# Projections three batches ahead of the scores, with four sets of stacked operands

### Which function is being tuned?

```python
Qn = layernorm(Q, g_pre, b_pre); Kn = layernorm(K, g_pre, b_pre)
q = (Qn @ Wq.T).reshape(B, LQ, H, DH_Q)
k = (Kn @ Wk.T).reshape(B, LK, H, DH_Q)
v = (V @ Wv.T).reshape(B, LK, H, DH_V)
L = clip(einsum('bqhd,bkhd->bhqk', q, k) / TEMP, -10000.0, 10000.0)
O = einsum('bhqk,bkhd->bqhd', softmax(L), v)
O = layernorm(O, g_ln, b_ln)
O = O + gelu(O @ Wo.T)
x = x + tanh(g_xattn) * O          # Q is layernorm(x), K and V are the context
# the block behind it, on h = layernorm(x): h + shared MLP(h) + the two best of 16 experts,
# each with at most 500 rows; x = x + tanh(g_ffn) * that
```

### What does the change do?

Projections run for batch t+3 in step t instead of t+2, and normalisation for t+4 instead of t+3; the pipeline starts a step earlier, and `k_stacked`, `q_stacked` and `v` have four buffers instead of three. The maxima stay one batch ahead. `q_stacked` is no longer cleared, and ones are set only in the last 32 partitions of `k_stacked`. Gelu writes over its input, so the two gelu buffers and the wait for them are gone. The order of work within a step stays.

```diff
 
 
 def lead_gelu(nc, act, m, c):
-    if c > 1:
-        act.wait_ge(m.x1_done, c - 1)
-    nc.scalar.activation(m.ge[c % 2][:, :, :], batches(m.proj, c), ACT.Gelu).then_inc(m.gelu_done, 1)
+    nc.scalar.activation(batches(m.proj, c), batches(m.proj, c), ACT.Gelu).then_inc(m.gelu_done, 1)
 
 
 def lead_statistics(nc, dve, m, c):
 
     s = c % 2
     dve.wait_ge(m.gelu_done, c + 1)
-    nc.vector.scalar_tensor_tensor(batches(m.x, c), m.ge[s][:, :, :], m.tanh[0:LQ, 0:1],
+    nc.vector.scalar_tensor_tensor(batches(m.x, c), batches(m.proj, c), m.tanh[0:LQ, 0:1],
                                    batches(m.x, c), ALU.mult, ALU.add).then_inc(m.x1_done, 1)
     dve.wait_ge(m.x1_done, c + 1)
     nc.vector.memset(m.h_carrier[:, 0:1], 0.0)
...
 
 
 
-    PER = [("zT", 2), ("nT0", 2), ("nT1", 2), ("OT", -1), ("mT1", 0), ("Q", 2), ("K0", 2),
-           ("K1", 2), ("V0", 2), ("V12", 2), ("mT0", 1), ("oT", -1), ("OP", -1)]
+    PER = [("zT", 3), ("nT0", 3), ("nT1", 3), ("OT", -1), ("mT1", 0), ("Q", 3), ("K0", 3),
+           ("K1", 3), ("V0", 3), ("V12", 3), ("mT0", 1), ("oT", -1), ("OP", -1)]
     NR = 3
-    order = [(name, t + ahead) for t in range(-2, B + 1) for name, ahead in PER if 0 <= t + ahead < B]
+    order = [(name, t + ahead) for t in range(-3, B + 1) for name, ahead in PER if 0 <= t + ahead < B]
     place = {item: i for i, item in enumerate(order)}
     with ExitStack() as ctx:
         def sb(name, shape, dt=F32):
...
         k_rows = [nc.dram_tensor(f"k_rows{s}", (128, 2 * KH * LK), BF16, kind="Internal").ap() for s in range(2)]
 
 
-        kt = several(3, "k_stacked", [128, HP, LK], BF16)
-        qt = several(3, "q_stacked", [128, HP, 2, LQ], BF16)
-
-        v = several(3, "v", [128, KT, H, 2 * DH])
+        kt = several(4, "k_stacked", [128, HP, LK], BF16)
+        qt = several(4, "q_stacked", [128, HP, 2, LQ], BF16)
+
+        v = several(4, "v", [128, KT, H, 2 * DH])
 
         mx = pair("score_max", [LQ, H])
         mxn = pair("minus_max", [LQ, H])
...
                                  ).then_inc(k_kept[s], 16)
 
                 def stack_q(b):
-                    s, w = b % 2, b % 3
+                    s, w = b % 2, b % 4
                     sp.wait_ge(q_kept[s], 16 * (b // 2 + 1))
-                    if b > 2:
-                        sp.wait_ge(scores_done, 6 * (b - 2))
+                    if b > 3:
+                        sp.wait_ge(scores_done, 6 * (b - 3))
                     src = q_rows[s].rearrange("(g p) (l c) -> l p g c", g=4, l=2)
                     for c in range(2):
                         sp.dma_start(qt[w][32 * c:32 * c + 32, :, :, :].rearrange("p (g k) i q -> p g (k i q)", k=KH),
...
                                  src[1]).then_inc(qt_loaded[w], 16)
 
                 def stack_k(b):
-                    s, w = b % 2, b % 3
+                    s, w = b % 2, b % 4
                     sp.wait_ge(k_kept[s], 16 * (b // 2 + 1))
                     src = k_rows[s].rearrange("(g p) (l c) -> l p g c", g=4, l=2)
                     for c in range(3):
                         sp.dma_start(kt[w][32 * c:32 * c + 32, :, :].rearrange("p (g k) t -> p g (k t)", k=KH),
                                      src[c % 2]).then_inc(kt_loaded[w], 16)
 
-                sp.wait_ge(kt_ones, 3)
-                sp.wait_ge(qt_cleared, 3)
-                for t in range(-2, B):
-                    if has(t + 4):
-
-                        sp.wait_ge(norm_done, t + 3)
-                        load_ctx(sp, ins, m, t + 4, t % 2)
-                    if has(t + 2):
-                        keep_q(t + 2)
-                        keep_k(t + 2)
-                        stack_q(t + 2)
-                        stack_k(t + 2)
+                sp.wait_ge(kt_ones, 4)
+                for t in range(-3, B):
+                    if has(t + 5):
+
+                        sp.wait_ge(norm_done, t + 4)
+                        load_ctx(sp, ins, m, t + 5, (t + 5) % 2)
+                    if has(t + 3):
+                        keep_q(t + 3)
+                        keep_k(t + 3)
+                        stack_q(t + 3)
+                        stack_k(t + 3)
                     if t % 2 == 0 and has(t):
                         zero_rows(t // 2)
                     if t == B - 2:
...
                         max_rows(t, 1)
                     if has(t - 1):
                         o_rstd(t - 1)
-                    if has(t + 2):
-                        q_pairs(t + 2)
                     if has(t + 3):
-                        rstd_and_shift(t + 3)
+                        q_pairs(t + 3)
+                    if has(t + 4):
+                        rstd_and_shift(t + 4)
                     if t == B:
                         lead_rstd(nc, pool, m, 0)
                     if has(t - 1):
...
                     if has(t + 1):
                         if has(t - 1):
                             pool.wait_ge(ol_done, t)
-                        elif has(t + 2):
-                            pool.wait_ge(qd_done, 2 * (t + 2) + 2)
+                        elif has(t + 3):
+                            pool.wait_ge(qd_done, 2 * (t + 3) + 2)
                         max_rows(t + 1, 0)
                     if t == B:
                         lead_rstd(nc, pool, m, 1)
                     if has(t - 1):
                         add_to_x(t - 1)
 
-                for s in range(3):
-                    nc.gpsimd.memset(qt[s][:, :, :, :], 0.0).then_inc(qt_cleared, 1)
-                    nc.gpsimd.memset(kt[s][:, :, :], 1.0).then_inc(kt_ones, 1)
-                for s in range(3):
+                for s in range(4):
+                    nc.gpsimd.memset(kt[s][MAX, :, :], 1.0).then_inc(kt_ones, 1)
+                pool.wait_ge(kt_ones, 4)
+                for s in range(4):
                     for t in range(KT):
                         last = nc.gpsimd.memset(v[s][:, t, :, DH:2 * DH], 1.0)
                 last.then_inc(ones_set, 1)
-                for t in range(-3, B + 1):
+                for t in range(-4, B + 1):
                     step(t)
 
             @block.vector
...
                     if o:
                         take_sums(t - 1)
                     if p:
-                        affine_x(t + 2)
+                        affine_x(t + 3)
                     if x:
                         maximum(t + 1, 0)
                     if s:
...
                     project_o(t - 1)
 
                 def step(t, clips):
-                    p, x, s, o = has(t + 2), has(t + 1), has(t), has(t - 1)
+                    p, x, s, o = has(t + 3), has(t + 1), has(t), has(t - 1)
                     if t == B - 1:
                         last_scores(t, clips)
                         return
                     if x:
                         scores_for_max(t + 1, 0, clips)
                     if p:
-                        transpose_x(t + 2)
-                        transpose_ctx("nT0", t + 2, norm[t % 2], 0)
+                        transpose_x(t + 3)
+                        transpose_ctx("nT0", t + 3, norm[(t + 3) % 2], 0)
                     if s:
                         score_unit(t, 0, clips)
                     if x:
                         scores_for_max(t + 1, 1, clips)
                     if p:
-                        transpose_ctx("nT1", t + 2, norm[t % 2], 1)
+                        transpose_ctx("nT1", t + 3, norm[(t + 3) % 2], 1)
                     if o:
                         transpose_o(t - 1)
                     if x:
```

More of the change, by code:

```diff
@@ L379, in attention @@
         mrow_done = sem("minus_max_rows_done")
-        qt_cleared, kt_ones = sem("q_stacked_cleared"), sem("k_stacked_ones_set")
+        kt_ones = sem("k_stacked_ones_set")
         q_kept = [sem(f"q_rows_written{s}") for s in range(2)]
         k_kept = [sem(f"k_rows_written{s}") for s in range(2)]
-        qt_loaded = [sem(f"q_stacked{s}") for s in range(3)]
-        kt_loaded = [sem(f"k_stacked{s}") for s in range(3)]
+        qt_loaded = [sem(f"q_stacked{s}") for s in range(4)]
+        kt_loaded = [sem(f"k_stacked{s}") for s in range(4)]
         raw_done = sem("raw_scores_done")
@@ L541, in max_rows @@
                     nc.gpsimd.tensor_tensor(
-                        qt[b % 3][MAX, slots(k), :, :], mT[MAX, :].unsqueeze(1).to_broadcast([32, HH, LQ])
+                        qt[b % 4][MAX, slots(k), :, :], mT[MAX, :].unsqueeze(1).to_broadcast([32, HH, LQ])
                         .rearrange("p (g i) q -> p g i q", i=2),
@@ L734, in step @@
                 def step(t, clips):
-                    n, p, x, s, o = has(t + 3), has(t + 2), has(t + 1), has(t), has(t - 1)
+                    n, p, x, s, o = has(t + 4), has(t + 3), has(t + 1), has(t), has(t - 1)
                     clips = clips and s
@@ L761, in step @@
                     if n:
-                        statistics(t + 3, [0, 1])
+                        statistics(t + 4, [0, 1])
                     if clips:
@@ L767, in step @@
                     if p:
```

(55 more changed lines are left out.)

### What does the profiler show before the change?

One profiled execution on the slowest core, in us unless ns is written; L12 is line 12 of the kernel. 1 busy time (PEld: TensorE's weight loads), 2 busy tenths in 40 slices (PEclk: granted clock), 3 DMA queues, 4 the chain that ended last, 5 costly groups with the idle time before them and its releaser, 6 DMA issues. The chain is left out here.

```text
span 1154.6 us, 20937 instructions
## 1 busy us (share of the span) xinstructions
PE 990.3 (86%) x7428; PEld 685.7 (59%) x7428; DVE 619.1 (54%) x1890; ACT 510.9 (44%) x934; POOL 578.6 (50%) x874
## 2 busy tenths in 40 slices
PE   2478899889889898988988985799989999999994
PEld 1355666666566666766666763466655666556662
DVE  4256767666567675766766765588851222122221
ACT  0235565656557455555555655566621111111110
POOL 3334555546446364554553645165570545565555
PEclk8689999989889899889988999599999999999998
DMA  6224342433423434234234240222113344556522
GB/s 183 76 71 136 91 125 84 128 92 88 120 82 96 113 89 120 81 105 108 85 105 106 76 142 18 77 69 66 37 52 107 79 114 107 116 117 133 130 58 20
DMA packets 100829, 109.75 MB, mean 95 GB/s; under 512 B 32488, under 2 KB 87680, under 8 KB 100730
## 3 DMA queue, kind: packets, MB, share of 16 engines
q1 hardware_dynamic: 68576, 99.79, 30.8%
q0 software_dynamic: 30720, 7.92, 4.9%
q10 hardware_dynamic: 1434, 0.75, 0.3%
HBM read 70.60 MB, written 44.71 MB: 100 GB/s over the span
## 5 line engine op out<-in xcount | busy, mean ns | idle before, releaser
L691 DVE TENSOR_REDUCE score_max<-max_ring 100x1 f32<-100x361 f32 x512 | 268.1, 528 | 131.6 <-PE max_ring L1018 131.0
L1018 PE MATMUL max_ring<-k_stacked,q_stacked 96*100 96x361 bf16 x512 | 177.3, 348 | 85.8 <-DMA k_stacked<-k_rows 81.4
L541 POOL TENSOR_TENSOR q_stacked<-minus_max_T,quarter_rows_bf 32x800 bf16<-32x800 bf16 x64 | 97.1, 1517 | 287.0 <-ACT minus_max_T L882 287.0
L844 ACT ACTIVATE probs<-scores 121x800 f32<-121x800 f32 x189 | 158.2, 837 | 42.6 <-PE scores L1039 41.1
L1703 POOL DMA_INDIRECT out<-y,output_row x64 | 126.7, 1980 | 26.1 <-issue 26.1
L1018 PEld LDWEIGHTS max_ring<-k_stacked,q_stacked 96*100 96x100 bf16 x512 | 67.2, 131 | 121.5 <-issue 107.0
L1787 ACT ACTIVATE expert_silu<-gate_psum 128x500 f32<-128x500 f32 (+1 forms) x48 | 28.1, 586 | 209.9 <-PE up_psum L1740 209.9
L1817 DVE TENSOR_TENSOR hidden<-expert_silu,up_psum 128x500 f32<-128x500 f32 (+1 forms) x48 | 32.3, 674 | 154.8 <-ACT expert_silu L1787 154.8
L1067 PE MATMUL sum_bank<-probs,v 120*32 120x100 f32 (+1 forms) x3072 | 109.8, 262 | 4.1 <-ACT probs L844 3.8
L1039 PE MATMUL scores<-q_stacked,k_stacked 128*121 128x200 bf16 x756 | 106.7, 266 | 0.0
L1067 PEld LDWEIGHTS sum_bank<-probs,v 120*32 120x32 f32 (+1 forms) x3072 | 65.8, 112 | 62.2 <-ACT probs L844 35.3
(11 more groups left out here) (206 smaller groups left out, 1780.7 us busy)
## 6 DMA issues: line engine op xcount, KB each, us to landing
k_stacked<-k_rows SPq DMA_DIRECT2D x96, 180.5 KB, 3.4
k_rows<-k_hi_and_lo SPq DMA_DIRECT2D x32, 361.0 KB, 3.1
ctx_raw<-in_ctx SPq DMA_DIRECT2D x32, 360.0 KB
q_stacked<-q_of_pairs_rows SPq DMA_DIRECT2D x96, 100.0 KB, 2.7
expert_rows_weighted<-zeros SPq DMA_DIRECT2D x16, 503.9 KB
rows<-expert_rows_weighted SPq DMA_DIRECT2D x16, 503.9 KB
q_of_pairs_rows<-q_of_pairs SPq DMA_DIRECT2D x32, 200.0 KB, 1.9
expert_gate<-in_w_gate SPq DMA_DIRECT2D x16, 352.0 KB, 5.9
```

What stands on the lines that cost most here:

```text
L541: nc.gpsimd.tensor_tensor(qt[b % 3][MAX, slots(k), :, :], mT[MAX, :].unsqueeze(1).to_broadcast([32, HH, LQ]) .rearrange("p (g i) q -> p g ...
L691: nc.vector.reduce_max(mx[b % 2][:, h:h + 1], mring[h % 2][0:LQ, 0:LK], axis=X).then_inc(max_emptied[h % 2], 1)
L844: nc.scalar.activation(probs[u % 2][0:KN[u % KT], :, :].rearrange("p (c h) q -> p c (h q)", c=2), score_banks(b, u)[0:KN[u % KT], :, 0:4 * ...
L1018: nc.tensor.matmul(mring[i][0:LQ, 0:LK], qt[b % 3][ALL, 2 * g + k, i, :], kt[b % 3][ALL, 2 * g + k, :], start=True, stop=True).then_inc(ma ...
```

### How long did it take before?

| | |
|---|---|
| time, median of 3 runs | 1166.56 us (1165.63 to 1168.68) |
| profiled execution: time, span | 1156.28 us, 1154.6 us |
| mean granted clock of TensorE | 0.926 |
| busy, whole span: PE, DVE, POOL, ACT | 86%, 54%, 50%, 44% |
| attention steps | from 53.9 us to about 712 us |
| VectorE, sums copied out (L696) | 0.56 us |
| VectorE, affine of x (L648), both halves | 0.67 us |
| VectorE, one maximum (L691) | 0.53 us |
| VectorE, minus maximum (L678) and its spreading (L685) | 0.16 us, 0.17 us |

### What happened to the run time?

The kernel now needs 10.0% less time.

The kernel after takes 1051.22 us (median of 4 runs, 1050.05 to 1055.07), the kernel before beside it 1167.62 us (1165.63 to 1172.3): a ratio of 0.9004, 95% interval [0.8967, 0.904], or 116.4 us less. The profiled execution of after took 1051.6 us with a span of 1049.9 us. That of before, with 1156.28 us, is faster than the runs that the median was taken from; the two traces differ by 1154.6 - 1049.9 = 104.7 us.

A forecast was written before the change was run, and what follows sets the result against it. TensorE was taken to set the attention stage's pace, its only large wait being for the key-stacking copies. 1166.6 - 74 (waits) - 40 (clock) + 16 (seam) = 1068.6 us; predicted 1068 us, range 1046 to 1092.

The forecast's parts named there:

- the clock: TensorE in the attention steps: without the waits most dips vanish, some 25 of 30 steps gain 1.6 us, 40 us.
- The waits: TensorE's waits for the copies stacking a batch's keys, 81.4 us: nearly all go except the first, leaving 74 us gain.
- The price at the seam: Between steps: VectorE's 2.1 us before TensorE may transpose the maxima arrives about 0.5 us late, 16 us in 30 steps.
- The fill: Pipeline start: another projection-only step replaces the first wait, 7.06 us; no gain counted, start-up fills cost about the same.
- The other side: Whole attention stage: TensorE, busy throughout, gets a lower clock and the wait moves; about 1175 us, chance of slower 0.03.

### Why was the prediction right, and where its terms were off?

**The main cause.** TensorE sets the pace of the attention steps, and before the change it stood idle at the start of nearly every one until the keys' way through DRAM and back was over: 81.4 us in 31 waits, 2.4 us in a steady step. With the projections a step earlier the same copies, still 3.4 us to landing, end long before they are wanted, and no wait for them is left. With everything else of the change in place but the copies of the keys held back, so that TensorE waited 3.1 us a step again, the kernel took 1206.6 us instead of 1051.2 us; the earlier projections bring nothing without the earlier keys. With the other edits alone, gelu in place and the smaller clears, it took 1169.8 us against 1176.1 us (ratio 0.998, interval 0.994 to 1.002), which is no difference.

**The second half of the gain, the clock.** The prediction said that the waits also lower TensorE's clock and that this would end with them, worth 40 us: 25 dips, that is stretches at 1.2 GHz behind a wait, of 1.6 us each. The mechanism held. In the steady steps the granted clock rose from 0.93 to 1.00. The two traces give 39.0 us for it, but made up otherwise: 22 dips in 28 steps, 19 of 1.6 us and three of 2.85 us. That the product came so close is partly luck. That the idleness is the cause, and not the load, was shown by giving TensorE four products of no use to do in each wait: the keys' way was not shortened, 0.9 us a step of idle time was left, yet the clock was 1.00 in the mean, with one dip, and the kernel went from 1174.6 to 1126.1 us (ratio 0.962, interval 0.954 to 0.970). The Trainium skill, page "TensorE: Matmul & The Clock Gate", section "HAM oscillation — how this bites in real kernels", describes this pattern in a kernel with few rows: it waits for a DMA between its bursts of matmuls and begins each burst with a halved clock. The trace of the kernel before agrees for most steps: behind waits over 1.5 us, 22 of 24 began with one (the two steps that fill the pipeline left out).

**The waits.** The prediction took 74 us, all but the first wait, the filling of the pipeline. The trace gives 66.1 us in 28 steps and 6.84 and 1.37 us at the ends, 74.3 us, and all of it went. One more wait at the same place, 3.25 us ahead of the step at 95.86 us, is put down to "issue" by the profile and was in no term; it went too.

**The price at the seam.** The prediction said that VectorE's work at the turn of a step, hidden by the wait until then, would delay TensorE by 0.5 us, 16 us in all (0.5 us in 30 steps is 15 us). It is 0.42 us a step, 11.6 us in 28 steps, and only partly where it was said to be: the wait that the profile shows, 0.2 us, is for the affine of x, which holds the PSUM bank of the next transpose, and a slip of 0.16 us of the weight load is put down to the small steps behind the maximum. The maxima were named and the bank was not.

**The fill.** The prediction took the start as even, with one more projection step in place of the first wait, 7.06 us. That step costs 8.9 us (50.54 to 59.45 us), and the first step with products for the maxima begins 5.2 us later (its transposes of x at 59.45 instead of 54.23 us). But the two steps from there on take 12.1 and 16.4 us instead of 20.0 and 21.8 us: their waits of 6.84 and 3.25 us are gone, and the granted clock in them is 1.00 instead of 0.76 and 0.88. So the steady steps begin 8.0 us earlier. With the 3.2 us behind them the two ends give 11.2 us, where the terms held 8.2 us for them, the waits of 6.84 and 1.37 us.

**The size.** 1068 us was forecast and 1051.2 us measured, inside the range of 1046 to 1092 us; the gain was sized at 98.6 us and was 116.4 us. The two traces account for 104.7 us of it, 6 us more than forecast, by the seam and the ends. The remaining 12 us are a term that was mis-sized, the clock: its 40 us were read from a profiled execution of 1156.28 us, at a mean clock of 0.926, that had four steps in a row (from 115.8 to 190 us) at full clock behind waits of 1.30 to 2.82 us. Later executions of the same kernel were at 0.907 to 0.922 and took 1164 to 1183 us. In a typical one there is more clock to win back. No trace of such an execution was kept, but the kernel with gelu in place and the smaller clears alone, which takes the same time, has one, of 1169.66 us: its 28 steady steps lose 50.2 us to the clock instead of 39.0 us. The four products in the wait won 48.5 us of medians, while its trace is only 29.0 us shorter than that profiled execution (1154.6 to 1125.6).

**The other side.** The prediction's way to a loss, a lower clock under full load, did not come: in the steady steps of the kernel after TensorE was busy 459 of 465 us, with eight products of no use in each wait of the kernel before 566 of 567 us, and the granted clock was 1.00 in both.

### What carries over to other kernels?

Give a round trip through DRAM inside a software pipeline a whole stage of slack where the buffers allow it, not the rest of one; look for it as a wait of the pacing engine that comes back once a stage and ends on a DMA. Price such a wait on TensorE with what follows it: add the slow matmuls behind it to the wait, here 1.4 to 2.1 us on top of 2.4 to 3.1 us. And before counting the whole wait as gain, list what other engines do at that point in time, for they have been using it.

### What was not expected?

- Work without any use made the kernel faster: 3.72 us of it in each step took 2.3% off the time, 2.0 us of it 3.8%. The gain of the full change, 10.0%, comes from removing the wait instead of filling it.
- Whether the clock fell went with the length of the wait. In four traces, those of the kernel before, of gelu in place and the smaller clears alone, and of the two kernels with the key copies held back, 20 waits between two steps were up to 1.5 us long and none was followed by a dip, a stretch at 1.2 GHz; of 99 longer ones, up to 4.2 us, 89 were (the two waits that fill the pipeline left out). What spared the other 10, among them waits of 2.82 and 3.15 us in the kernel before, stays open. Length is not all: behind four products of no use, waits of 1.71, 1.76, 1.80 and 1.99 us were spared, and one of 2.41 us was not.
- A dip came in two sizes: with the first 5 us of the step at 0.50 it cost 2.5 to 3.0 us, otherwise mostly 1.6 us. In the kernel with waits of 3.1 us, 12 of 28 were of the larger size.
- With that the time of the kernel before scatters by itself, 1164 to 1183 us, and goes with the mean clock, 0.922 to 0.907, which suggests the number and size of the dips it happens to have (they were counted in one execution only); the kernel after, which has none in its steady steps, stays within 1050 to 1055 us.
